# Relative-position attention on one core: the products with the values move between the scores and the first-pass jobs of a step

**Profile.** How to read it: one execution, slowest core, us unless ns; L and a number is a source line. 1 busy time by engine, 2 the same in 40 slices (tenths; PEclk the granted TensorE clock), 3 DMA queues, 4 the chain that set the end, 5 groups by cost and what they waited for, 6 DMA issues and landing times. The chain is left out here.

```text
span 3107.6 us, 57671 instructions
## 1 busy us (share of the span) xinstructions
PE 2808.5 (90%) x24582; PEld 1416.9 (46%) x24582; DVE 1708.4 (55%) x2597; ACT 1429.9 (46%) x2572; POOL 509.8 (16%) x1307
## 2 busy tenths in 40 slices
PE   4849999899999999999999999899999858999997
PEld 2414344434444353444445444534543345676665
DVE  2746766577466747665774767476577131322122
ACT  1412665466355636645663665366466512323231
POOL 1450211112011101111110211011011111112112
PEclk9956999999999999999999999899999968999998
DMA  2691001200400040021004001300000024002000
GB/s 72 180 149 16 2 2 20 39 1 2 52 8 2 2 58 1 2 36 24 2 2 52 8 2 14 46 2 2 2 8 2 8 60 109 7 7 62 7 14 14
DMA packets 116756, 85.17 MB, mean 27 GB/s; under 512 B 64462, under 2 KB 111922, under 8 KB 116498
## 3 DMA queue, kind: packets, MB, share of 16 engines
q1 hardware_dynamic: 116498, 81.48, 14.5%
HBM read 54.06 MB, written 26.90 MB: 26 GB/s over the span
## 5 line engine op out<-in xcount | busy, mean ns | idle before, releaser
L789 ACT ACTIVATE pr<-st_ps 128x512 f32<-128x512 f32 x2048 | 1092.4, 597 | 927.3 <-PE st_ps L693 558.9
L856 DVE TENSOR_REDUCE mx<-sc_ps 128x1 f32<-128x1024 f32 x1024 | 1237.5, 1222 | 505.1 <-PE sc_ps L623 268.2
L693 PE MATMUL st_ps<-qs,ks 105*128 105x512 bf16 (+9 forms) x2560 | 647.7, 346 | 34.0 <-ACT pr L789 31.4
L623 PE MATMUL sc_ps<-ks,qs 105*128 105x512 bf16 (+7 forms) x2304 | 668.2, 357 | 8.7 <-ACT bt L775 3.4
L836 POOL COPY pw<-pr 32x128 f32<-32x128 f32 (+2 forms) x1136 | 325.4, 286 | 1905.8 <-ACT pr L789 1846.7
L712 PE MATMUL o_ps<-pr,vs 128*17 128x512 f32 (+9 forms) x5120 | 569.7, 525 | 0.1
L693 PEld LDWEIGHTS st_ps<-qs,ks 102*128 102x128 bf16 (+1 forms) x2560 | 188.4, 99 | 580.4 <-ACT pr L789 317.1
L623 PEld LDWEIGHTS sc_ps<-ks,qs 105*128 105x128 bf16 (+1 forms) x2304 | 224.2, 99 | 216.1 <-DVE mx L856 19.2
L896 DVE TENSOR_TENSOR st_ps<-st_ps,bt 128x148 f32<-128x148 f32 (+2 forms) x704 | 172.9, 285 | 151.5 <-PE st_ps L693 147.7
L1211 PE MATMUL hp_ps<-x1t,w1s 128*128 128x512 f32 x512 | 234.1, 612 | 20.6 <-ACT hid L1270 13.7
L634 PE MATMUL sc_ps<-ident,bt 128*32 128x96 f32 (+2 forms) x6016 | 247.0, 234 | 5.2 <-issue 5.2
(11 more groups left out here) (158 smaller groups left out, 1513.2 us busy)
## 6 DMA issues: line engine op xcount, KB each, us to landing
qs<-q_parts SPq DMA_DIRECT2D x48, 256.0 KB
ks<-k_parts SPq DMA_DIRECT2D x48, 256.0 KB, 19.1
q_parts<-parts SPq DMA_DIRECT2D x32, 192.0 KB, 2.9
k_parts<-parts SPq DMA_DIRECT2D x32, 192.0 KB, 3.0
v_ones<-vst SPq DMA_DIRECT2D x8, 576.0 KB, 4.0
vs<-v_ones SPq DMA_DIRECT2D x8, 576.0 KB, 25.6
xn<-in_L_attn_hidden_states SPq DMA_DIRECT2D x8, 512.0 KB, 5.1
attended<-on SPq DMA_DIRECT2D x8, 512.0 KB, 3.8
```

What stands on the lines that cost most here:

```text
L623: mm = pe.matmul(bank[:, a - lo:e - lo], qs[0:rows, buf, c, h, P * i:P * i + P], ks[0:rows, buf, h, a:e], start=fresh, stop=True, skip_gro ...
L693: mm = pe.matmul(st[:, u % RING, a - CH * c:e - CH * c], ks[0:rows, buf, h, P * kt:P * kt + P], qs[0:rows, buf, c, h, a - CH * c:e - CH * ...
L789: act.activation(pr[:, s % RING, h, :], st[:, u % RING, :], ACT.Exp).then_inc(s_exp, 1)
L856: dve.tensor_reduce(mx[:, TPC * h + i, half:half + 1], sc[:, j % 2, :], AX.X, ALU.max).then_inc(s_dtk, 1)
```

**Starting point.**

| | us |
|---|---|
| median of three runs | 3103.25 |
| profiled execution, own time | 3109.64 |
| its span in the profile | 3107.6 |
| TensorE matmul busy | 2808.5 (90%) |
| VectorE busy | 1708.4 (55%) |
| ScalarE busy | 1429.9 (46%) |
| GpSimd busy | 509.8 (16%) |
| TensorE busy between 300 and 2300 us | 1900.24 of 2000.00 |
| VectorE busy between 300 and 2300 us | 1307.47 of 2000.00 |
| ScalarE busy between 300 and 2300 us | 1095.74 of 2000.00 |
| granted TensorE clock between 300 and 2300 us | 0.97 |

**Task.**

```python
# B=2, S=2048, E=256, H=16 heads of HD=16, MAX_REL=20
q, k, v = proj(Wq, bq), proj(Wk, bk), proj(Wv, bv)             # (B, H, S, HD)
idx = clip(pos[None, :] - pos[:, None], -MAX_REL, MAX_REL) + MAX_REL
attn1 = einsum('bhqd,bhkd->bhqk', q, k)
attn2 = einsum('bhqd,qkd->bhqk', q, rel_k[idx])
attn = softmax((attn1 + attn2) / sqrt(HD), axis=-1)
w1 = einsum('bhqk,bhkd->bhqd', attn, v)
w2 = einsum('bhqk,qkd->bhqd', attn, rel_v[idx])
x = layernorm(hidden + (w1 + w2) @ Wo.T + bo)
# then a feed-forward with 8 experts, 2 chosen per sequence, and a last layernorm
```

**Modification.** The products with the values of step s - 1 are issued on TensorE directly behind the scores of heads 0 and 1 of step s. They were the last thing of the step before. No instruction is added or removed, and the other engines' programs stay as they are. The products' waits stay too: for the fourth exponential of step s - 1, and, in a chunk's first step, for the copy that empties the accumulator of the chunk before. ScalarE makes that copy behind the exponentials of heads 0 and 1 of the chunk's second step.

```diff
             for s in range(STEPS):
                 scores(s, 0)
                 scores(s, 1)
+                if s:
+                    sums(s - 1)
                 mine = len(steps[s])
                 for i in range(mine):
                     if i == 1:
@@ -731,8 +733,6 @@
                 if mine < 2:
                     scores(s, 2)
                     scores(s, 3)
-                if s:
-                    sums(s - 1)
             sums(STEPS - 1)
```

**Forecast.** TensorE was taken to bound the attention stage (busy 1900 of 2000 us); 114 us for band steps plus 60 for chunk starts, less some 30 of old waits, gave about +140 us, or 3243; predicted 3240 us, range 3175 to 3290.

**Outcome.** Run time went up by 8.9%.

The changed kernel takes 3383.61 us (median of four runs, 3372.45 to 3387.7) against 3103.04 us: 1.0889 times the time before, with a 95% interval of 1.0851 to 1.0927. That is 280 us slower, where 137 were forecast.

The account below looks back on a forecast made before the run.

Parts of the forecast that it names:

- the sign: Whole kernel: slower, as hidden waits come into the open; chance 0.92 of slower by over 0.5%, 0.04 of faster.
- the chunk starts: First products of each chunk wait for ScalarE's copy, 1.8 to 2.3 us; over 31 chunks about 60 us.
- the steps with a band: Moved products wait for the fourth exponential, estimated mean 0.65 us; over 176 such steps about 114 us.
- old waits: Scores' waits for exponentials, 31.4 us in all before the change; some 30 us taken off the sum.
- The chain: Band step: maximum, bands, exponentials end 2.6 us behind the first job; products reached at 1.65 us, standing about 0.9 us.
- Steps with neither wait: Steps without a band, away from chunk starts: moved products should fit with almost no wait; no cost in the sum.

Follow-up runs that it names:

- The two cures: Kernel before, products in their old place, with the accumulator copied in the chunk's first step and bands of heads 2 and 3 added before the first maximum: 1.0239, 3183.11 us.

**Why the direction was right and the size was not.**

The main cause of the 280 us is that TensorE issues in order, and the products with the values, 1.05 us in each step, no longer lie where they covered waits for the other engines. There are two such waits. One is for the copy that empties the accumulator at the start of each chunk; it cost about 119 us, 48 of them through the clock. The other is for exponentials that wait on VectorE's maximum and bands in steps with a band; it cost most of the 128 us by which the steps behind them grew. Two edits that leave TensorE's order alone show it: with the copy made one step earlier the kernel took 1.0525 times the time before instead of 1.0889, and with that and the bands added ahead of the maximum 1.0348. A smaller part, some 69 us in the attention stage, stays when both edits are made and comes with the new order of TensorE's work.

**What bounds the stage, and the sign.** The forecast said that TensorE bounds the stage, that no work goes away, and that hidden waits come into the open. That held. TensorE's waits for exponentials rose from 31 to 103 us and those for the copy from 4 to 69 us. The sum was 60 us for the chunk starts and 114 for the steps with a band, less 30 for old waits: 144 us. Its four terms missed by 59, 14, 30 and 29 us, in the order below, and with these it comes to the 276 us by which the attention steps grew.

**The chunk starts, forecast at 60 us, cost 119.** This is the largest miss. The wait was sized well: 69.0 us in 31 waits. Missing from the sum was TensorE's clock. With the copy late, TensorE stood for 1.5 to 2.9 us in the second steps of nearly all chunks (80.6 us in sum, 5.5 before), in one or two pieces, and in 26 of these steps the granted clock then fell to 0.50 (1.2 GHz), mostly for 3.4 us; eight products took 1.91 us instead of 1.05. That lost 48 us more at half clock than before. With the copy made earlier both went together: the falls that begin in these steps went from 26 to 1, and the steps from 277.9 to 157.6 us. The Trainium skill, in the page "TensorE: Matmul & The Clock Gate", section "HAM oscillation — how this bites in real kernels", tells of a kernel whose waits between bursts of matmuls put it back to half clock at every tile of its loop. The trace agrees, in 26 of the 32 chunks. But the wait alone is not enough: with the bands added first and the copy as late as before (69.0 us of waits again), 16 falls began in these steps.

**The steps behind a band, forecast at 114 us, cost 128, and the place of the wait was misread.** The chain was right: the maximum of 1.23 us, two bands, two exponentials. But the forecast let TensorE arrive at the products before it stood. It stands a little earlier, at the next step's scores of head 1, which need the bank that the third exponential frees. This mattered: with only the products behind steps without a band moved, the kernel still took 1.0529 times the time before, and the time was in the steps behind a band, whose own products had stayed. What was taken from them was the other piece of products, the one between a band step's second job and the next scores. It left 1.68 us of work against a third exponential that ends after 2.28 us. With the products left in the band steps instead, the steps behind them were as fast as before (688 us against 678), but the band steps themselves grew from 657 to 822 us, as now the scores of head 3 waited for the first exponential. So what each band step needs is cover between a job and the scores whose bank depends on that job's maximum.

**The 30 us taken off for old waits were wrong in sign.** The forecast took off 30 us, as if the waits of scores for exponentials would end with the change. They are the very waits that the products used to shorten, and they tripled, from 31 to 103 us. Without this term the same sum would have been 174 us.

**Steps with neither wait were put at nothing; they cost 29 us, and the order itself has a price.** With the copy made earlier and the bands first in both kernels, the move still costs 1.06%, about 33 us. This is a net figure: in the old order the earlier copy makes ScalarE stand for 51.4 us until the last products are issued, and the second steps of the chunks took 182.8 us there against 156.0 with the products moved. All other steps got 69 us longer with the move, 52 of them busy time rated at full clock with the same instructions. Over all steps such busy time grew by 47 us (2014.6 to 2061.7), and 27 of the 47 lie in the 128 steps whose second job ends with the bands' matmuls (490.6 us with the products in the old place, 517.5 with them moved). Those matmuls use 32 columns of the array each, and the products 17 or 18. In the old order such a job is followed by the products, which start 0.21 us before its modelled end on average; after the change it is followed by scores, which start 0.07 us before its end. The Trainium skill, in the page "TensorEngine Tiling (Array Packing)", section "Key Properties", says that a change of tiling mode drains the engine, while tiles of one mode run in parallel. The trace fits that, as the old order put two runs of narrow matmuls side by side, but no run here took this apart, so it is argued, not shown.

**What stays open.** The two cures cost 74 us in the old order. By the place of the time, 24 us of it are in the second steps of the chunks, behind the early copy, and 39 in the steps with a band, whose maxima now come later (29 of the 39 are half clock); no run made one cure alone in the old order. The 67 us of longer busy time were not split between lost overlap at each wait and the new order. Why the clock falls behind some waits and not behind others of the same length stays open too.

**What to carry to other kernels.**

On an engine that issues in order, a block of work that waits for nothing new is also cover for what follows; before it is moved, list for each later instruction which other engine's chain it waits for, and whether the work that is left in between still lasts as long as that chain (here 1.68 us against 2.28 us). Look at rare places as hard as at the steady step: the 31 chunk starts that wait for a copy, out of 511 steps, made two fifths of the loss. And a wait of a few microseconds on TensorE may be paid again at half clock, so price it from a stretch of the trace in which the clock did fall.

**What the runs showed of the hardware.**

- The clock fell though the waits were short and broken up: in the chunk start shown, TensorE stood for 0.81 us, ran for 0.39 us, stood for 1.57 us, and then ran at a granted clock of 0.50 for 3.4 us. The median stretch at half clock in the attention stage lasts 3.41 us in the kernels before and after, the longest 10.24 us. Idle time alone does not decide it: with the bands added first, TensorE waited for the copy for 69.0 us in 31 waits as in the changed kernel, but 16 falls began in those steps instead of 26.
- In the attention stage the falls rose from 26 to 53 with the change, and the time lost to them from 56 to 120 us, out of 276 us in all. With the copy made earlier there were 30 falls, and 67 us lost.
- Waits cost more than their gaps. Matmuls of successive scores and jobs overlap by 0.16 us in the records, whose ends are modelled; where TensorE stands between them, that overlap is lost as well. In the steps behind a band, busy time rated at full clock rose by 43 us (640.2 to 683.3) beside 79 us of idle time; how much of the 43 is lost overlap and how much the new order is not known.
